# Query projection of a macaron attention block: fp32r hi/lo parts replaced by scaled f16 hi/lo parts

## The chip, the cores and the metric

The kernel runs on one core of a Trainium2 chip. The metric is the device time of one execution in microseconds. The kernel before has a median of 848.93 us over three runs (848.09 to 849.24).

A core has five engines that run their own instruction streams: TensorE (PE, with its weight loads listed apart as PEld), VectorE (DVE), ScalarE (ACT), GpSimd (POOL) and SyncE (SP), which only issues DMAs here. The streams meet through semaphores: an instruction can wait until a semaphore has reached a value, and can raise one when it ends.

## The reference: what is computed

A block of three residual layers over x of shape (32, 256, 128), that is 8192 tokens of 128 channels, in fp32:

```python
x = x + 0.5 * ffn(layernorm(x))
x = x + attention(layernorm(x))
x = x + 0.5 * ffn(layernorm(x))
```

The attention layer normalises again (rms_norm with gamma), projects to q, k and v for 16 heads of 64, and lets each block of 32 queries see its own block of 32 keys and the one before, with a causal window of 32. Each head's output is multiplied by a sigmoid gate and goes through W_out. The ffn is a token-shift mix, a sigmoid branch and a squared-relu branch. Its operands here matter little; what is changed lies in the attention layer, at the query projection and the scores:

```python
qkv = rms_norm(x, gamma) @ W_qkv
scores = einsum('bhnqd,bhnkd->bhnqk', q_blocks, k_context) / sqrt(64)
```

## The kernel before, in words

The kernel takes 512 tokens as a group; there are 16 groups. All of x stays in SBUF. A slot of the steady loop belongs to one group and has four quads (q = 0 to 3) of 128 tokens; `each_slot` writes out slots -1 to 15 for each engine. Every engine's order is written out by hand in the program text, and semaphores alone couple the engines.

Since q = z Wq and k = z Wk with z the normalised input, a head's scores are z (Wq Wk^T) z^T. The kernel computes the 128x128 product Wq Wk^T of each of the 16 heads once, in the prologue ("the fold", `folded_qk`, in four banks of PSUM), and then for each group and head t = fold^T z^T (`query_head`, lines 322 to 327), 128x512 numbers. The scores of a quad are then products of t with the turned z itself (`scores`, line 554).

The product of fold and z must be more exact than one pass of a reduced type allows, so both operands are split: a high part and a low part, the rest. `query_head` adds three matmuls, low fold by high z, high fold by low z, high by high. Before, the parts have the type fp32r. The fold's high part is written by ScalarE (`folded_out`, line 650), its low part by VectorE (`fold_low`, line 1009). The turned z is split once for a group by VectorE (`z_split`, lines 895 and 896). ScalarE takes each head's result out of PSUM into t (`query_out`, line 635): four heads in a quad, one in each of banks 2 to 5.

A quad on TensorE is, in order: the scores of the next quad (line 554), the spread of the softmax factor (372), the output product (379), the spread of the softmax shift (578), four query heads for a coming group (324 to 326), small units that depend on q (ffn products, lines 282 to 300, or transposes of z and y, line 275), the products of probabilities with z (396 and 401), further small units. The products write banks 2 to 5, so they wait until ScalarE has taken the four heads out of those banks.

A quad on ScalarE is: the normalisations of z and y (664; q = 2 and 3), the high part of the probabilities (671), the exponentials (781), in quads 0 and 3 a copy for the ffn's own split (612), the four heads (635), the turned z and y (622, 603), a tanh (618) in quads 1 and 3, the masks for the scores to come (763), and the products out of PSUM (676). The scores of the next quad are added on top of the masks, so TensorE's line 554 waits for line 763.

In the prologue ScalarE scales and turns out the weights, then normalises y of the second group (`act.activation(y[0]...)`, line 730), writes the fold's high parts for the first half (`folded_out(0)`), scales the v weights (640), and so on up to the turned z of group 0 (622). VectorE's `z_split(0)` and TensorE's first query head follow from that.

Of the kernel before, what the change touches and what calls it, by code (L numbers as in the profile page):

```python
# [5 lines left out]
TOKENS, DIM, HEADS, HEAD_DIM = 8192, 128, 16, 64  # L6
SEQ, WINDOW = 256, 32
GROUP = 512
# [41 lines left out]
def macaron(nc, x_in, gamma, w_qkv, w_gates, b_gates, w_out, w_r, w_k, w_v, mu_r, mu_k, consts, out):  # L50
# [8 lines left out]
    with ctx:  # L59
        def sb(name, shape, dtype=f32):  # L60
            return ctx.enter_context(nc.sbuf_tensor(name, shape, dtype))

        def sem(name):
            return ctx.enter_context(nc.semaphore(name))
# [12 lines left out]
        wg = sb("wg", [128, 32])  # L77
        fold_qk = [sb(n, [128, HEADS, 128], f32r) for n in ("fold_qk_hi", "fold_qk_lo")]
        fold_vo = sb("fold_vo", [128, HEADS, 128])
# [8 lines left out]
        z_prev = [sb(f"z_prev{i}", [128, TILES, 2, DIM], f16) for i in range(2)]  # L88
        zT_hi = sb("zT_hi", [128, GROUP], f32r)
        zT_lo = sb("zT_lo", [128, GROUP], f32r)  # L90
        z = sb("z", [128, TILES, DIM])
# [73 lines left out]
        s_wkhi, s_wklo = sem("s_wkhi"), sem("s_wklo")  # L165
        s_khi, s_klo = ([sem(f"{n}{i + 1}") for i in range(2)] for n in ("s_khi", "s_klo"))
        s_link, s_store = sem("s_link"), sem("s_store")

# [31 lines left out]
        def fold_heads(dst, odd, hb):  # L200
            return dst[:, 8 * hb + odd:8 * hb + odd + 7:2, :]
# [54 lines left out]
        def _(pe):  # L256
# [203 lines left out]
            def prologue():  # L460
# [17 lines left out]
                folded_qk(0)  # L478
                folded_qk(1)
                turn(6, y[0], s_yTp[0], 2, s_y[0], s_yT[0])  # L480
                stay_awake(7, 5)
# [110 lines left out]
        def _(act):  # L592
# [40 lines left out]
            def query_out(bank, gg, h):  # L633
                act.wait_ge(s_t, HEADS * gg + h + 1)
                act.activation(t[gg % 2][:, h, :], ps[:, bank, :], ACT.Copy).then_inc(s_tev, 1)  # L635

# [10 lines left out]
            def folded_out(hb):  # L647
                act.wait_ge(s_fold, hb + 1)
                for odd in range(2):
                    act.activation(fold_heads(fold_qk[0], odd, hb), fold_bank(2 * odd + hb), ACT.Copy  # L650
                                   ).then_inc(s_foldhi, 1)

# [60 lines left out]
            def prologue():  # L713
# [12 lines left out]
                weights_out(2)  # L726
                weights_out(3)
                act.wait_ge(s_norm1, 1)
                for i in range(TILES):
# [89 lines left out]
        def _(dve):  # L819
# [15 lines left out]
            for i in range(2):  # L835
                dve.memset(zT[i][:, 0:WINDOW], 0.0)
                dve.memset(z_prev[i][0:32, 0:1, :, :], 0.0)
                dve.memset(yT[i][:, :, 0:1], 0.0)
            dve.memset(wg[:, HEADS:], 0.0)
            dve.memset(zeros[:, :], 0.0)  # L840
            dve.memset(mean_var[:, :, :], 1.0).then_inc(s_pad, 1)
# [51 lines left out]
            def z_split(gg):  # L893
                dve.wait_ge(s_zT, gg + 1)
                together(link(dve.tensor_copy(zT_hi[:, :], zT[gg % 2][:, WINDOW:])))
                dve.tensor_tensor(zT_lo[:, :], zT[gg % 2][:, WINDOW:], zT_hi[:, :].bitcast(f32), ALU.subtract  # L896
                                  ).then_inc(s_zsplit, 1)
# [89 lines left out]
            def prologue():  # L987
# [17 lines left out]
                def fold_low(n):  # L1005

                    hb, odd = n // 2, n % 2
                    dve.wait_ge(s_foldhi, n + 1)
                    dve.tensor_tensor(fold_heads(fold_qk[1], odd, hb), fold_bank(2 * odd + hb),
                                      fold_heads(fold_qk[0], odd, hb).bitcast(f32), ALU.subtract).then_inc(s_foldlo, 1)  # L1010

# [25 lines left out]
                together(link(moments(2, 0, range(TILES))))  # L1037
                together(link(aggregates(2)))
                together(linked(scale_and_bias(8, 12)))
                normalised(2, z, 0, s_z)  # L1040
# [247 lines left out]
```

## Time and profile before

| What | Value |
|---|---|
| median of the runs, lowest, highest | 848.93 us, 848.09, 849.24 |
| the profiled execution's own time | 849.89 us |
| its span, first to last instruction | 848.1 us |
| TensorE busy | 822.7 us, 97% of the span |
| VectorE busy | 729.5 us, 86% |
| ScalarE busy | 636.4 us, 75% |
| GpSimd busy | 131.8 us, 16% |
| mean granted TensorE clock | 0.992 of full speed |
| chain that ended last | PE 69%, DVE 17%, ACT 11% of the span |

How to read it: the busy shares say who works most, not who sets the end. The chain that ended last is followed back from the last instruction, at each step to what released it; where it passes through DVE and ACT, these engines set the time and TensorE is kept waiting or only just keeps up. Durations of matmuls overlap in the trace, so the cost of one is read from the distance between starts. In rows of the timeline a group of consecutive like instructions is one row, with the time from the first start to the last end.

### The profile page before, as it was taken

The numbers are of one execution on the slowest core, as the hardware profiler recorded it, in microseconds if no ns is written. First come the engines' busy times: TensorE is split into PE (matmuls) and PEld (weight loads), VectorE is DVE, ScalarE is ACT, GpSimd is POOL, SyncE is SP. The second block draws the span as 40 slices with busy tenths as digits, with TensorE's granted clock in tenths as the row PEclk, the third lists the DMA queues.
The fourth block names the chain that finished last, engine by engine and source line by source line (L and its number), as shares of the span: only waits on it lengthen the run. The fifth ranks groups of instructions, "written<-read, shape, count | busy, mean of one in ns | idle before, by whom it ended". The sixth has DMA issues, their size and how long they took to land.

```text
span 848.1 us, 17629 instructions
## 1 busy us (share of the span) xinstructions
PE 822.7 (97%) x6633; PEld 585.7 (69%) x6635; DVE 729.5 (86%) x2177; ACT 636.4 (75%) x1262; POOL 131.8 (16%) x118
## 2 busy tenths in 40 slices
PE   8989999999999999999999999999999999999877
PEld 5757666776777677677777667767776776676555
DVE  6888898988889898888989888898888888887886
ACT  5658779687877968787796877779687777866552
POOL 0010101212122121212212121221212122010100
PEclk9999999999999999999999999999999999999989
DMA  9200000000000000000000000000000000000000
GB/s 268 81 26 1 25 2 17 9 14 26 14 25 2 25 13 14 26 13 26 2 20 19 14 25 14 26 1 15 25 14 25 14 26 1 21 18 13 1 13 26
DMA packets 19300, 20.30 MB, mean 24 GB/s; under 512 B 2064, under 2 KB 13328, under 8 KB 19216
## 3 DMA queue, kind: packets, MB, share of 16 engines
q1 hardware_dynamic: 18640, 19.17, 7.2%
q8 instruction: 53, 0.87, 0.4%
q14 instruction: 31, 0.25, 0.1%
q10 hardware_dynamic: 576, 0.01, 0.0%
HBM read 6.85 MB, written 4.19 MB: 13 GB/s over the span
## 4 chain that ended last, share of the span: by engine, by line
PE 69%; DVE 17%; ACT 11%; issue 1%; DMA 0%; POOL 0%; DVEq 0%; ACTq 0%
PE ps L379 20%; PE ps L554 11%; PE ps L300 6%; PE ps L396 5%; PE ps L324 5%; PE ps L325 5%; PE ps L326 5%; ACT t L635 4%; DVE m_half L1122 3%; ACT P_hi L671 3%; PE ps L578 2%; PE ps L401 2%; PE ps L372 2%; ACT P L781 2%; DVE shift_rows L1131 2%
## 5 line engine op out<-in xcount | busy, mean ns | idle before, releaser
L379 PE MATMUL ps<-fold_vo,U 128*128 128x128 f32 x2048 | 243.0, 277 | 0.0
L379 PEld LDWEIGHTS ps<-fold_vo,U 128*128 128x128 f32 x2048 | 238.4, 193 | 6.6 <-issue 3.5
L671 ACT ACTIVATE P_hi<-P 128x512 f16<-128x512 f32 x128 | 78.5, 631 | 118.1 <-DVE P L912 116.7
L676 ACT ACTIVATE U<-ps 128x512 f32<-128x512 f32 x256 | 132.3, 616 | 19.4 <-PE ps L401 19.4
L635 ACT ACTIVATE t<-ps 128x512 f32<-128x512 f32 x256 | 140.3, 606 | 7.5 <-PE ps L326 2.5
L1122 DVE TRANSPOSE_TENSOR_REDUCE m_half<-ps 128x16 f32<-128x512 f32 x128 | 89.5, 710 | 43.6 <-PE ps L554 36.1
L554 PE MATMUL ps<-t,zT 128*32 128x512 f32 x1024 | 124.4, 603 | 1.3 <-ACT ps L763 0.6
L324 PE MATMUL ps<-zT_hi,fold_qk_lo 128*128 128x512 f32 x256 | 101.2, 395 | 0.8 <-DVE zT_lo L896 0.8
L325 PE MATMUL ps<-zT_lo,fold_qk_hi 128*128 128x512 f32 x256 | 101.0, 394 | 0.0
L326 PE MATMUL ps<-zT_hi,fold_qk_hi 128*128 128x512 f32 x256 | 100.9, 394 | 0.0
L916 DVE TENSOR_TENSOR P_lo<-P,P_hi 128x1024 f16<-128x1024 f32 x64 | 78.1, 1221 | 24.8 <-ACT P_hi L671 24.8
L1141 DVE TRANSPOSE_TENSOR_REDUCE d_half<-P 128x16 f32<-128x512 f32 x128 | 82.9, 686 | 0.0
L912 DVE TENSOR_TENSOR P<-P,ps 128x512 f32<-128x512 f32 x128 | 81.8, 680 | 0.9 <-PE ps L372 0.9
L781 ACT ACTIVATE P<-ps 128x512 f32<-128x512 f32 x128 | 69.2, 593 | 14.7 <-PE ps L578 13.8
L763 ACT ACTIVATE ps<-cst 128x512 f32<-128x512 f32 x126 | 71.1, 611 | 0.0
L1208 POOL TENSOR_TENSOR xk<-yT 128x512 f32<-128x512 f32 x29 | 30.1, 1040 | 244.2 <-DVE zT_lo L896 145.6
L554 PEld LDWEIGHTS ps<-t,zT 128*32 128x32 f32 x1024 | 27.0, 110 | 59.4 <-issue 51.2
L1224 POOL TENSOR_TENSOR x<-x,tanh_r 128x512 f32<-128x512 f32 x28 | 35.6, 1273 | 183.6 <-DVE nbias L872 139.3
L1213 POOL TENSOR_TENSOR xk_lo<-xk,xk_hi 128x512 fp32r<-128x512 f32 x27 | 34.6, 1280 | 154.1 <-DVE x L920 154.1
L324 PEld LDWEIGHTS ps<-zT_hi,fold_qk_lo 128*128 128x128 f32 x256 | 48.4, 189 | 13.4 <-issue 1.0
L325 PEld LDWEIGHTS ps<-zT_lo,fold_qk_hi 128*128 128x128 f32 x256 | 48.3, 189 | 11.1
L326 PEld LDWEIGHTS ps<-zT_hi,fold_qk_hi 128*128 128x128 f32 x256 | 48.3, 189 | 10.7
(136 smaller groups left out, 1261.7 us busy)
## 6 DMA issues: line engine op xcount, KB each, us to landing
z_own<-z_parts SPq DMA_DIRECT2D x16, 256.0 KB, 2.3
out_dram<-x SPq DMA_DIRECT2D x15, 256.0 KB, 2.3
z_prev<-z_parts SPq DMA_DIRECT2D x16, 192.0 KB, 2.6
t<-in_L_attn_W_qkv_dram SPq DMA_DIRECT2D x3, 512.0 KB, 5.9
z_prev<-z_parts SPq DMA_DIRECT2D x16, 48.0 KB, 2.2
x<-in_L_attn_x_dram SPq DMA_DIRECT2D x2, 256.0 KB, 3.2
t<-in_L_attn_W_out_dram SPq DMA_DIRECT2D x1, 512.0 KB, 8.2
cst<-in_constants_dram SPq DMA_DIRECT2D x1, 280.0 KB, 6.2
```

Of the source, the lines that this page charges most:

```text
L324: mm(ps[:, bank, :], fold_qk[1][:, h, :], zT_hi[:, :], start=True, stop=False)
L325: mm(ps[:, bank, :], fold_qk[0][:, h, :], zT_lo[:, :], start=False, stop=False)
L326: mm(ps[:, bank, :], fold_qk[0][:, h, :], zT_hi[:, :], start=False, stop=True).then_inc(s_t, 1)
L379: op = mm(ps[:, bank, 0:128], U[:, h, :, :].rearrange("p b q -> p (b q)"), fold_vo[:, h, :], start=(h == 0), stop=(h == HEADS - 1))
L554: op = mm(S[32 * j:32 * j + 32, i, :], zT[own][:, keys:keys + 32], t[own][:, :, 32 * b:32 * b + 32], start=False, stop=True, skip_group_ch ...
L635: act.activation(t[gg % 2][:, h, :], ps[:, bank, :], ACT.Copy).then_inc(s_tev, 1)
L671: act.activation(P_hi[:, i, :], P[quad % 2][:, i, :], ACT.Copy).then_inc(s_phi, 1)
L676: act.activation(U[:, :, b, :], prod(b).rearrange("p (h q) -> p h q", q=WINDOW), ACT.Copy).then_inc(s_uev, 1)
L781: act.activation(P[(q + 1) % 2][:, i, :], S[:, i, :], ACT.Exp).then_inc(s_exp, 1)
L912: dve.tensor_tensor(half, half, ps[:, bank, :], ALU.mult).then_inc(s_pn, 1)
L1122: op = dve.tensor_reduce(m_half[:, HEADS * i:HEADS * i + HEADS], S[:, i, :].rearrange("p (h n) -> p h n", n=32), AX.X, ALU.max, negate=Tru ...
L1141: op = dve.tensor_reduce(d_half[:, HEADS * i:HEADS * i + HEADS], P[(q + 1) % 2][:, i, :].rearrange("p (h n) -> p h n", n=32), AX.X, ALU.ad ...
```

## The change

The four operand tiles (fold high and low, turned z high and low) get the type f16. f16 has a narrow exponent, so the fold is brought to a fixed size first. ScalarE squares the four banks of the fold and sums each row (`folded_squares`, four activations with an accumulated output, into tiles of the ffn that nobody reads yet). TensorE adds the partitions by one matmul with a tile of ones. VectorE reduces the four columns, forms about 2^14 divided by the root of the sum by integer arithmetic on its bits (`fold_scale`), and its reciprocal (`fold_unscale`). The fold's high part is written with `scale=fold_scale[:, 0:1]`, its low part by a scalar_tensor_tensor in place of a tensor_tensor. Each of the 256 evacuations of a head then multiplies by `fold_unscale[:, 0:1]`: a scale that is read from a column of 128 numbers in SBUF, where before it was the constant 1.

```diff
-        fold_qk = [sb(n, [128, HEADS, 128], f32r) for n in ("fold_qk_hi", "fold_qk_lo")]
+        fold_qk = [sb(n, [128, HEADS, 128], f16) for n in ("fold_qk_hi", "fold_qk_lo")]
...
-        zT_hi = sb("zT_hi", [128, GROUP], f32r)
-        zT_lo = sb("zT_lo", [128, GROUP], f32r)
+        zT_hi = sb("zT_hi", [128, GROUP], f16)
+        zT_lo = sb("zT_lo", [128, GROUP], f16)
...
                 folded_qk(1)
+                pe.wait_ge(s_squares, 4)
+                take(6)
+                mm(ps[:, 6, 0:4], ones[:, :], squares[:, :], start=True, stop=True).then_inc(s_squaresum, 1)
+                holder[6] = (s_scale, 1)
                 turn(6, y[0], s_yTp[0], 2, s_y[0], s_yT[0])
...
-                act.activation(t[gg % 2][:, h, :], ps[:, bank, :], ACT.Copy).then_inc(s_tev, 1)
+                act.activation(t[gg % 2][:, h, :], ps[:, bank, :], ACT.Copy, scale=fold_unscale[:, 0:1]).then_inc(s_tev, 1)
...
             def folded_out(hb):
                 act.wait_ge(s_fold, hb + 1)
+                act.wait_ge(s_scale, 1)
                 for odd in range(2):
-                    act.activation(fold_heads(fold_qk[0], odd, hb), fold_bank(2 * odd + hb), ACT.Copy
-                                   ).then_inc(s_foldhi, 1)
+                    act.activation(fold_heads(fold_qk[0], odd, hb), fold_bank(2 * odd + hb), ACT.Copy,
+                                   scale=fold_scale[:, 0:1]).then_inc(s_foldhi, 1)
+
+            def folded_squares(hb):
+                act.wait_ge(s_fold, hb + 1)
+                for odd in range(2):
+                    unread = (xr, xk, kact, tanh_r)[2 * hb + odd][1]
+                    act.activation(unread[:, :].rearrange("p (j c) -> p j c", c=128), fold_bank(2 * odd + hb), ACT.Square,
+                                   accum_out=squares[:, 2 * hb + odd:2 * hb + odd + 1]).then_inc(s_squares, 1)
...
                 weights_out(3)
+                folded_squares(0)
+                folded_squares(1)
                 act.wait_ge(s_norm1, 1)
...
-                    dve.tensor_tensor(fold_heads(fold_qk[1], odd, hb), fold_bank(2 * odd + hb),
-                                      fold_heads(fold_qk[0], odd, hb).bitcast(f32), ALU.subtract).then_inc(s_foldlo, 1)
+                    dve.scalar_tensor_tensor(
+                        fold_heads(fold_qk[1], odd, hb), fold_bank(2 * odd + hb), fold_scale[:, 0:1],
+                        fold_heads(fold_qk[0], odd, hb), ALU.mult, ALU.subtract).then_inc(s_foldlo, 1)
...
                 together(link(aggregates(2)))
+
+                dve.wait_ge(s_squaresum, 1)
+                together(link(dve.tensor_reduce(square_sum[:, :], ps[:, 6, 0:4], AX.X, ALU.add)))
+                together(link(dve.tensor_scalar(fold_scale[:, :].bitcast(i32), square_sum[:, :].bitcast(i32), -0.5,
+                                                float(0x5F3759DF + (14 << 23)), ALU.mult, ALU.add)))
+                dve.reciprocal(fold_unscale[:, :], fold_scale[:, :]).then_inc(s_scale, 1)
                 together(linked(scale_and_bias(8, 12)))
```

In the steady loop no instruction changes its place. In the prologue three engines get new ones. ScalarE before, in its prologue, from the last turned weights (t, line 644) over y of the second group, the fold's high parts and the v weights (t by gamma) to the turned z of group 0:

```order
L644 ACTIVATE t<-ps 128x512 x2
L730 ACTIVATE y<-x,nbias,nscale 128x128 x4
L650 ACTIVATE fold_qk_hi<-ps 128x4x128 x2
L603 ACTIVATE yT<-ps 128x2x256
L640 ACTIVATE t<-t,gam 128x1024
L650 ACTIVATE fold_qk_hi<-ps 128x4x128 x2
L644 ACTIVATE t<-ps 128x512 x2
L622 ACTIVATE zT<-ps 128x512
```

The same stretch of ScalarE now (the line numbers are those of the changed kernel):

```order
L653 ACTIVATE t<-ps 128x512 x2
L667 ACTIVATE xr,squares<-ps 128x512
L667 ACTIVATE xk,squares<-ps 128x512
L667 ACTIVATE kact,squares<-ps 128x512
L667 ACTIVATE tanh_r,squares<-ps 128x512
L749 ACTIVATE y<-x,nbias,nscale 128x128 x4
L660 ACTIVATE fold_qk_hi<-ps,fold_scale 128x4x128 x2
L612 ACTIVATE yT<-ps 128x2x256
L649 ACTIVATE t<-t,gam 128x1024
L660 ACTIVATE fold_qk_hi<-ps,fold_scale 128x4x128 x2
L653 ACTIVATE t<-ps 128x512 x2
L631 ACTIVATE zT<-ps 128x512
```

The four squares stand ahead of y, so y and all behind it move back; the order of the rest is the same. TensorE now, from the fold (line 346) to the turn of z (the four L280 with z); before, the row with squares and ones was not there and the others stood in this order:

```order
L346 MATMUL ps<-t 128x128 x16
L487 MATMUL ps<-squares,ones 128x4
L280 MATMUL ps<-cst,y 128x128 x4
L274 MATMUL ps<-zeros 128x512 x5
L339 MATMUL ps<-cst,t 128x128 x8
L274 MATMUL ps<-zeros 128x512 x5
L280 MATMUL ps<-cst,z 128x128 x4
```

The new matmul stands behind the fold and ahead of the turn of y, and waits for all four squares.

## Rows read from the trace of the kernel before

**Rows 1.** The page's first part: busy time, share of the span, instructions.

```profile
PE 822.7 (97%) x6633; PEld 585.7 (69%) x6635; DVE 729.5 (86%) x2177; ACT 636.4 (75%) x1262; POOL 131.8 (16%) x118
```

**Rows 2.** TensorE's timeline, one steady group: start us, us, engine, line, operation, tiles, count.

```profile
301.98 0.40 PE L324 MATMUL ps<-zT_hi,fold_qk_lo 128*128 128x512 f32 x1
...
304.75 1.05 PE L300 MATMUL ps<-ffn_wT,kact 128*128 128x128 f32 x8
305.74 0.39 PE L396 MATMUL ps<-P_hi,z_own 32*128 32x512 f16 x4
...
306.83 0.38 PE L401 MATMUL ps<-P_lo,z_prev 32*128 32x512 f16 x4
...
308.03 1.93 PE L554 MATMUL ps<-t,zT 128*32 128x512 f32 x16
...
320.52 1.92 PE L554 MATMUL ps<-t,zT 128*32 128x512 f32 x16
...
330.53 0.40 PE L396 MATMUL ps<-P_hi,z_own 32*128 32x512 f16 x4
...
332.42 1.92 PE L554 MATMUL ps<-t,zT 128*32 128x512 f32 x16
...
345.33 1.92 PE L554 MATMUL ps<-t,zT 128*32 128x512 f32 x16
...
355.31 0.39 PE L396 MATMUL ps<-P_hi,z_own 32*128 32x512 f16 x4
...
357.60 1.92 PE L554 MATMUL ps<-t,zT 128*32 128x512 f32 x16
```

**Rows 3.** The chain that ended last, quad 2 of that group: start us, us, what.

```profile
319.50 1.10 PE ps L300 x8
...
328.44 1.95 ACT t L635 x4
...
331.37 1.01 ACT ps L763 x2
```

**Rows 4.** Waits: who waited for whom, us in total, times, longest us.

```profile
PEld ps L554 <- ACT ps L763: 6.5, 16, 1.1
...
PE ps L578 <- DVE shift_rows L1131: 1.9, 1, 1.9
```

**Rows 5.** Groups by line: busy us, mean ns of one; idle before.

```profile
L635 ACT ACTIVATE t<-ps 128x512 f32<-128x512 f32 x256 | 140.3, 606 | 7.5 <-PE ps L326 2.5
...
L325 PEld LDWEIGHTS ps<-zT_lo,fold_qk_hi 128*128 128x128 f32 x256 | 48.3, 189 | 11.1
...
L269 PEld LDWEIGHTS ps<-zeros 128*128 128x128 bf16 x49 | 5.1, 106 | 6.9 <-issue 2.1 <-DVE mean_var L841 1.6
...
L715 ACT ACTIVATE ffn_wT<-ps 128x256 f32<-128x256 f32 x1 | 0.4, 383 | 2.3 <-PE ps L466 2.3
```

**Rows 6.** ScalarE's timeline, quad 1 and quad 0 of the steady loop.

```profile
315.21 2.63 ACT L635 ACTIVATE t<-ps 128x512 f32<-128x512 f32 x4
...
352.50 0.63 ACT L612 ACTIVATE xk_hi<-xk 128x512 fp32r<-128x512 f32 x1
353.02 2.10 ACT L635 ACTIVATE t<-ps 128x512 f32<-128x512 f32 x4
```

**Rows 7.** The timeline of the prologue, ScalarE and TensorE.

```profile
10.32 2.18 ACT L640 ACTIVATE t<-t,gam 128x1024 f32<-128x1024 f32 x2
...
15.36 1.08 ACT L644 ACTIVATE t<-ps 128x512 f32<-128x512 f32 x2
16.31 1.64 ACT L730 ACTIVATE y<-x,nbias,nscale 128x128 f32<-128x128 f32 x4
...
18.51 0.66 PE L275 MATMUL ps<-cst,y 128*128 128x128 f32 x4
...
24.32 0.60 ACT L622 ACTIVATE zT<-ps 128x512 f32<-128x512 f32 x1 [1.48 <-PE ps L275]
```

**Rows 8.** Stretches: length, busy PE, PEld, DVE, ACT, POOL; granted clock; DMA.

```profile
56.30:58.80 2.50, 2.50 (x6) 2.02 (x7) 2.50 (x7) 1.94 (x4) 1.04 (x1) 0.50 0.00 0
```

More of the change, by code:

```diff
@@ L77, in macaron @@
         wg = sb("wg", [128, 32])
-        fold_qk = [sb(n, [128, HEADS, 128], f32r) for n in ("fold_qk_hi", "fold_qk_lo")]
+        fold_qk = [sb(n, [128, HEADS, 128], f16) for n in ("fold_qk_hi", "fold_qk_lo")]
+        squares = sb("squares", [128, 4])
+        ones = sb("ones", [128, 128])
+        square_sum, fold_scale, fold_unscale = (sb(n, [128, 1]) for n in ("square_sum", "fold_scale", "fold_unscale"))
         fold_vo = sb("fold_vo", [128, HEADS, 128])
@@ L166, in macaron @@
         s_khi, s_klo = ([sem(f"{n}{i + 1}") for i in range(2)] for n in ("s_khi", "s_klo"))
+        s_squares, s_squaresum, s_scale = (sem(n) for n in ("s_squares", "s_squaresum", "s_scale"))
         s_link, s_store = sem("s_link"), sem("s_store")
@@ L839, in _ @@
             dve.memset(wg[:, HEADS:], 0.0)
+            dve.memset(ones[:, :], 1.0)
+            dve.memset(squares[:, :], 0.0)
             dve.memset(zeros[:, :], 0.0)
@@ L895, in z_split @@
                 together(link(dve.tensor_copy(zT_hi[:, :], zT[gg % 2][:, WINDOW:])))
-                dve.tensor_tensor(zT_lo[:, :], zT[gg % 2][:, WINDOW:], zT_hi[:, :].bitcast(f32), ALU.subtract
+                dve.tensor_tensor(zT_lo[:, :], zT[gg % 2][:, WINDOW:], zT_hi[:, :], ALU.subtract
                                   ).then_inc(s_zsplit, 1)
```

## The prediction

> **What bounds the kernel now.** I read the busy shares first, then TensorE's timeline of one steady group, then the chain that ended last, and then ScalarE's timeline beside it. TensorE is busy 97% of the span, ScalarE 75% [rows 1], which looks as if every nanosecond taken off a matmul came back. The timeline is finer. The scores (line 554) start at 308.03, 320.52, 332.42, 345.33 and 357.60 us [rows 2]; from one to the next is a quad: 12.49 (quad 1), 11.90 (quad 2), 12.91 (quad 3) and 12.27 us (quad 0), a group of 49.57 us. The groups between about 134 and 717 us repeat this within 0.05 us, twelve of them. In quads 0, 1 and 3 TensorE goes from one product to the next without a gap that an engine made. In quad 2 the chain leaves TensorE: line 300 ends at 320.60, then come VectorE's tanh_r and what follows on it, ScalarE's four heads at 328.44, the masks that end at 332.38, and 0.04 us later the scores [rows 3, 2]. TensorE's own work just fits into those 11.8 us; sixteen times its scores waited for the masks [rows 4]. So two engines are tied there, and the one that gets slower wins. The reader should see that a nearly full TensorE and a critical ScalarE go together.
>
> **The query matmuls.** Twelve of them run from 301.98 to 304.75 us, 0.231 us each [rows 2]. No full-size f16 matmul stands in the trace. The nearest are the probability products, four f16 matmuls of 512 columns side by side in four row groups: from the first such set at 305.74 to the sixth at 306.83 is 1.09 us, 0.218 us a set [rows 2]. I take 0.217: 0.014 us less, 0.17 us in a quad, and 768 x 0.014 = 10.8 us over the whole kernel if all of it came through. The bounds: 0 (the type gives nothing) and 0.014. A change of type between neighbouring matmuls may cost something; two are added in a quad (fp32r to f16 and f16 to f32). The step from the f32 product at 304.75 to the f16 one at 305.74 is 0.99 us where eight at the usual 0.111 would be 0.89 [rows 2], so at most 0.10 us a switch, and there the tile shape changes too. I take 0 and keep 0.10 for the range.
>
> The weight loads get shorter too: fp32r ones take 189 ns, bf16 ones 106 [rows 5]. If a load had to be waited for, a query matmul would cost at least 0.189 + 0.217 = 0.41 us; it costs 0.231 [rows 2], so the loads run beside the matmuls and their saving is worth nothing.
>
> The Trainium skill says otherwise in one place: "TensorE: Matmul & The Clock Gate", Part 3, "The mechanism", has loads overlap matmuls in flight only when the row group differs, and all query matmuls use the same full array. The spacing above contradicts it here. By that rule the 83 ns of each load would come back, a rival below.
>
> **The heads out of PSUM.** 256 activations get their scale from a column in SBUF instead of a constant. No row shows exactly that form. A constant-scale one takes 606 ns at 512 elements and 383 at 256, 0.87 ns an element [rows 5]. In a row they start 0.48 us apart (two in 1.08 us, line 644) [rows 7], and one that reads SBUF and writes SBUF is followed 0.52 us after its start (line 612, 352.50 to 353.02) [rows 6]. At 1024 elements that would be 0.52 + 0.45 = 0.97 us. The activations with gamma as a column scale start 2.18 - 1.14 = 1.04 us apart [rows 7]: 0.07 more. The normalisations have two columns, scale and bias: four in 1.64 us [rows 7], 0.38 us apart, where 128 elements without columns would be 0.52 - 0.33 = 0.19: 0.19 for two, 0.095 for one. I take 0.09 us a head, as spacing and not only as latency, because both groups show it between starts. Bounds: 0 (latency alone) and 0.10. 256 x 0.09 is 23 us of ScalarE; what counts is where it falls.
>
> The Trainium skill, "ScalarE: Activation LUTs", section "What ACT_TABLE_LOAD costs", gives about 93 ns for each column operand. That rule speaks against the change, and the trace agrees with it at 0.07 to 0.095 us.
>
> **The four quads.** Quad 2: ScalarE works without a break from the exponentials to the masks, so its four heads make the chain 4 x 0.09 = 0.36 us longer and TensorE waits: +0.36, and the 0.17 us of the matmuls is not seen. Its products also wait for the fourth head: 328.44 + 1.95 = 330.39, products at 330.53 [rows 3, 2], so the hand-over costs about 0.1 us.
>
> Quad 0: ScalarE has line 612 ahead of the heads, so these go at its own pace from 353.02, and the last ends at 355.12 [rows 6]. TensorE's products, which need the banks, start at 355.31 [rows 2]. With the change the last head ends at 355.12 + 0.36 = 355.48, products at 355.58; TensorE would have been there at 355.31 - 0.17 = 355.14. So +0.27 instead of -0.17.
>
> Quad 1: the heads take 2.63 us for four [rows 6], so TensorE paces them. The last head's end moves by -0.17 + 0.09 and still lies just ahead of where TensorE wants the banks: -0.15. Quad 3 has line 612, but eight products and four transposes behind the heads cover it: also -0.15.
>
> A group: 0.36 + 0.27 - 0.15 - 0.15 = +0.33 us; twelve of them +4.0. At the ends (slots 0, 1 and 14), where the ScalarE copy or the other units are missing, the quads sum to about -0.4. The steady loop: **+3.6 us**.
>
> **The prologue.** The fold's matmuls are done when TensorE turns y, at 18.51 us. Before, ScalarE was through line 730 by 17.95 (16.31 + 1.64) and the turned z was there at 24.92 (24.32 + 0.60) [rows 7]. Now the squares start at about 17.85, when the first half of the fold is ready. Four at 0.48 end at about 19.9. They stand ahead of y: y 19.9 to 21.5. The sum of squares is on TensorE at about 20.0 to 20.2, then three small VectorE operations of about 0.2 us to 20.8. They delay VectorE's statistics of z by about 0.9, which stays hidden: the scale is ready before y is done. Two high parts to 22.6, the turned y to 23.1, the v weights with gamma (1.04) to 24.2, two high parts to 25.3, two turned weights to 26.3. TensorE turns the v weights from 24.2, fills up with five dummies (0.216 each) to 26.3 and turns z to 27.0; ScalarE has the turned z at 27.6. That is +2.7 us, and all that follows (z_split, the first head) waits for it. An accumulated square may cost more than a plain copy: 0 to 0.2 us each, which I put at 0.1, +0.4. TensorE is nearly idle from 18.5 to 21.5 now. In quad 0 of the first slot TensorE waited 1.9 us for line 578's rows [rows 4], and in the stretch after it the granted clock was 0.50, the 1.2 GHz level [rows 8]. At that level the 8 transposes, 5 dummies and 4 turns above take about 2 us more; I give it one in two, +1.0. The 48 heads' matmuls of the prologue give back no more than 0.3, since VectorE's chain to z of the second group is as late. The prologue: **+3.8 us**, bounds 2.3 and 5.5.
>
> The other edits cost nothing: the split of z (same shapes, VectorE waits there for TensorE anyway), the low part of the fold (a multiply more in the same pass, ahead of the turned z), two small memsets while x is loaded.
>
> **The sum.** 849.9 of the profiled execution + 3.6 + 3.8 = 857.3. The median of the runs is 1.0 below that execution, so **856.3 us**.
>
> **The rivals.** (a) ScalarE does not become the bound: the column operand only lengthens latency, or the tie in quad 2 has slack. Then quads 0, 1 and 3 give 0.17 each, 46 of them 7.8 us, against 3.3 of the prologue: 844.4. For it: in quads 1 and 3 ScalarE waits for others. Against it: the spacing of lines 640 and 730, and the chain through ScalarE. (b) The steady loop cancels (quad 0 keeps TensorE's pace, 0.36 - 3 x 0.12 = 0 a group) and the prologue stays at the high clock: 848.9 + 2.7 = 851.6. (c) Type switches cost 0.10 each, two in each of 30 TensorE-bound quads: +6, 862. (d) The change does not do what it says: f16 streams no faster than fp32r. Then quads 1 and 3 gain nothing: twelve groups at 0.63 us are 7.6, with the prologue's 3.8 and nothing given back 860.5. For it: both types stream 512 columns in one pass. Against it: 0.218 beside 0.231. (e) Loads not hidden before: 768 x 0.083 = 64 us less, 785; the spacing speaks against it.
>
> **How the numbers follow.** The forecast has 0.56, (a) 0.12, (b) 0.14, (c) 0.10, (d) 0.07, (e) 0.01. Within 0.2% (847.2 to 850.6, about what a measurement of this kernel can tell from no change) lie the low edges of (b) and of the forecast, 0.07. Faster: (a) and (e), 0.13. Slower: 0.80. The range is 849 to 862: it reaches (b) and (c) and leaves out (a) and the far end of (c) and (d). The switch at 0.10 and the cold clock together would go beyond it.
>
> **What would show it.** Query matmuls 0.217 us apart; heads 0.09 us longer and, in quads 0 and 2, 0.57 to 0.59 us apart. Quads of about 12.34, 12.26, 12.76 and 12.54 us (1, 2, 3, 0). In quad 0, products waiting for the last head; in quad 2, the scores waiting longer for the masks. The turned z of group 0 at about 28 to 29 us, and perhaps a low clock from about 21 us. The forecast is wrong if quad 2 stays at 11.9 or gets shorter (a), or if the step from the heads to the next f32 product is longer than a matmul (c).

## The result and the profile after

The changed kernel takes 857.24 us (median of four runs, 857.12 to 857.53), the kernel before 849.09 (four runs beside it). The ratio is 1.0097, with a 95% interval of 1.0084 to 1.0111: slower by about 8 us. The forecast was 856.3 us, with a range of 849 to 862.

The profiled execution took 857.12 us, with a span of 855.3, against 849.89 and 848.1 before. The page's first part, and the groups of the heads and the query matmuls (busy us, mean ns of one, idle before):

```profile
PE 815.0 (95%) x6635; PEld 514.9 (60%) x6637; DVE 729.8 (85%) x2182; ACT 655.5 (77%) x1270; POOL 131.7 (15%) x118
...
L644 ACT ACTIVATE t<-ps,fold_unscale 128x512 f32<-128x512 f32 x256 | 158.0, 699 | 2.2 <-PE ps L331 2.0
...
L330 PEld LDWEIGHTS ps<-zT_lo,fold_qk_hi 128*128 128x128 f16 x256 | 25.4, 99 | 22.9 <-issue 0.6
```

TensorE has 7.7 us less to do and the kernel is 8 us slower [rows 1]. ScalarE has 19 us more. A head out of PSUM takes 699 ns instead of 606 [rows 5]. The weight load halved, 99 ns from 189, and nothing came back for it.

TensorE's timeline of one steady group of the changed kernel: the scores that bound the quads (from one to the next are quads 1, 2, 3 and 0), the first products of quads 2, 3 and 0, and, in quad 3, the first and the fourth query matmul.

```profile
313.09 1.92 PE L563 MATMUL ps<-t,zT 128*32 128x512 f32 x16
...
325.46 1.93 PE L563 MATMUL ps<-t,zT 128*32 128x512 f32 x16
...
335.83 0.40 PE L401 MATMUL ps<-P_hi,z_own 32*128 32x512 f16 x4 [0.50 <-ACT t L644]
...
337.72 1.92 PE L563 MATMUL ps<-t,zT 128*32 128x512 f32 x16
...
344.16 0.39 PE L329 MATMUL ps<-zT_hi,fold_qk_lo 128*128 128x512 f16 x1
...
344.82 0.38 PE L329 MATMUL ps<-zT_hi,fold_qk_lo 128*128 128x512 f16 x1
...
348.19 0.40 PE L401 MATMUL ps<-P_hi,z_own 32*128 32x512 f16 x4
...
350.48 1.92 PE L563 MATMUL ps<-t,zT 128*32 128x512 f32 x16
...
360.76 0.40 PE L401 MATMUL ps<-P_hi,z_own 32*128 32x512 f16 x4 [0.36 <-ACT t L644]
...
363.06 1.92 PE L563 MATMUL ps<-t,zT 128*32 128x512 f32 x16
```

The two brackets are new: in quads 2 and 0 TensorE stands idle for 0.50 and 0.36 us until ScalarE has taken the fourth head out of its bank. From the first to the fourth query matmul it is 0.66 us here (344.16 to 344.82), and over the steady loop they start 0.217 us apart; before it was 0.231 [rows 2].

The quads of the steady loop, in us, from one start of the scores to the next:

| Quad | before [rows 2] | forecast | after |
|---|---|---|---|
| 1 | 12.49 | 12.34 | 12.36 |
| 2 | 11.90 | 12.26 | 12.26 |
| 3 | 12.91 | 12.76 | 12.76 |
| 0 | 12.27 | 12.54 | 12.58 |
| group | 49.57 | 49.90 | 49.97 |

Who waited for whom (us in total, times, longest), first the line of the kernel before, then two of the changed kernel:

```profile
PE ps L396 <- ACT t L635: 3.9, 6, 0.8
```

```profile
PE ps L401 <- ACT t L644: 16.4, 31, 1.4
PEld ps L563 <- ACT ps L782: 6.5, 16, 1.1
```

The products waited 16.4 us for heads in 31 places, 3.9 us in 6 places before. What the scores waited for the masks is the same as before, 6.5 us in 16 places [rows 4]: in quad 2 TensorE's new idle time lies at the products, ahead of the scores. The chain that ended last, quad 2 of the same group, in order of time, shows ScalarE's part of the chain:

```profile
332.40 0.97 ACT P L800 x2
333.37 2.31 ACT t L644 x4
335.68 0.49 ACT zT L631
336.17 0.49 ACT yT L612
336.65 1.02 ACT ps L782 x2
337.67 0.04 issue
337.72 1.92 PE ps L563 x16
```

The four heads take 2.31 us of the chain, 1.95 before [rows 3]: 0.36 more, and the quad is 0.36 longer.

The prologue of the changed kernel, its timeline on ScalarE and TensorE:

```profile
17.52 0.60 ACT L667 ACTIVATE xr<-ps 128x512 f32<-128x512 f32 x1 [1.29 <-PE ps L346]
...
18.02 0.20 ACT L667 ACTIVATION_READ_ACCUMULATOR xr<-ps 128x1 f32 x1
...
18.11 0.59 ACT L667 ACTIVATE xk<-ps 128x512 f32<-128x512 f32 x1
...
19.82 1.65 ACT L749 ACTIVATE y<-x,nbias,nscale 128x128 f32<-128x128 f32 x4
...
24.20 1.73 PE L339 MATMUL ps<-cst,t 128*128 128x128 f32 x8
...
27.48 0.60 ACT L631 ACTIVATE zT<-ps 128x512 f32<-128x512 f32 x1 [0.92 <-PE ps L280]
```

The turned z of group 0 is there at 28.08, before at 24.92 [rows 7]: 3.16 us later. The first scores of the kernel start 3.07 us later; before and after:

```profile
43.91 1.93 PE L554 MATMUL ps<-t,zT 128*32 128x512 f32 x16
```

```profile
46.98 1.92 PE L563 MATMUL ps<-t,zT 128*32 128x512 f32 x16
```

The whole span grew by 7.2 us, so about 4.1 are left for the steady loop with its ends. That figure is too small for what the loop costs, because the two executions differ in their last quad. Its first two microseconds (the granted clock stands third from the end of the row) and the scores at its two ends, before and after:

```profile
797.48:799.48 2.00, 2.00 (x13) 0.60 (x16) 1.08 (x3) 1.22 (x3) 0.00 (x0) 0.50 0.00 0
797.48 3.17 PE L554 MATMUL ps<-t,zT 128*32 128x512 f32 x16
808.44 1.92 PE L554 MATMUL ps<-t,zT 128*32 128x512 f32 x16
```

```profile
806.10:808.10 2.00, 2.00 (x18) 0.56 (x18) 1.86 (x6) 1.51 (x4) 0.00 (x0) 1.00 0.00 0
806.10 1.92 PE L563 MATMUL ps<-t,zT 128*32 128x512 f32 x16
815.80 1.92 PE L563 MATMUL ps<-t,zT 128*32 128x512 f32 x16
```

It took 10.96 us before, at a granted clock of 0.50, and 9.70 us after, at 1.00. Without these 1.26 us the loop with its ends costs about 5.4 us. The medians say nearly the same: 8.2 us in all, less 3.1 for the prologue, is 5.1.

### The profile page after: what moved, and what is told of

Its sections match the earlier page's. It is cut to its first block, busy times and chain, and to the rows that moved or that the text cites. A ratio compares the mean times of both kernels' runs of the same rounds, so it can differ in the third digit from the quotient of the medians.

```text
span 855.3 us, 17650 instructions
## 1 busy us (share of the span) xinstructions
PE 815.0 (95%) x6635; PEld 514.9 (60%) x6637; DVE 729.8 (85%) x2182; ACT 655.5 (77%) x1270; POOL 131.7 (15%) x118
## 4 chain that ended last, share of the span: by engine, by line
PE 60%; ACT 19%; DVE 19%; issue 2%; DMA 0%; DVEq 0%; ACTq 0%
PE ps L384 19%; PE ps L563 10%; ACT t L644 8%; PE ps L401 5%; PE ps L305 5%; ACT P L800 4%; PE ps L329 3%; ACT P_hi L688 3%; DVE m_half L1150 3%; PE ps L331 3%; PE ps L330 3%; PE ps L406 2%; PE ps L377 2%; PE ps L587 2%; DVE shift_rows L1159 2%
## 5 line engine op out<-in xcount | busy, mean ns | idle before, releaser
L644 ACT ACTIVATE t<-ps,fold_unscale 128x512 f32<-128x512 f32 x256 | 158.0, 699 | 2.2 <-PE ps L331 2.0
L329 PE MATMUL ps<-zT_hi,fold_qk_lo 128*128 128x512 f16 x256 | 98.5, 385 | 0.8 <-DVE zT_lo L917 0.8
L330 PE MATMUL ps<-zT_lo,fold_qk_hi 128*128 128x512 f16 x256 | 97.5, 381 | 0.0
L331 PE MATMUL ps<-zT_hi,fold_qk_hi 128*128 128x512 f16 x256 | 97.5, 381 | 0.0
L401 PE MATMUL ps<-P_hi,z_own 32*128 32x512 f16 x512 | 50.7, 378 | 16.7 <-ACT t L644 16.4
L401 PE MATMUL ps<-P_hi,z_prev 32*128 32x512 f16 x512 | 50.6, 374 | 0.0
L1246 POOL TENSOR_TENSOR kact<-kact 128x512 f32<-128x512 f32 x30 | 31.2, 1040 | 123.3 <-DVE shift_rows L1159 101.8
```

Of the source, the lines that this page charges most:

```text
L329: mm(ps[:, bank, :], fold_qk[1][:, h, :], zT_hi[:, :], start=True, stop=False)
L330: mm(ps[:, bank, :], fold_qk[0][:, h, :], zT_lo[:, :], start=False, stop=False)
L331: mm(ps[:, bank, :], fold_qk[0][:, h, :], zT_hi[:, :], start=False, stop=True).then_inc(s_t, 1)
L401: mm(prod(b), sides[i][r, q, low, :], P_hi[r, i, :], start=(low == 0 and i == 0), stop=False)
L644: act.activation(t[gg % 2][:, h, :], ps[:, bank, :], ACT.Copy, scale=fold_unscale[:, 0:1]).then_inc(s_tev, 1)
```

## The experiments

Theory A is that of the prediction: each column operand slows ScalarE's pace by 0.09 us, which costs where ScalarE's four heads are on the chain; f16 matmuls by themselves gain; the prologue is a separate cost. Theory B is the rival that the f16 operands themselves cost. Each time is a median, beside runs of the kernel before on the same chip (medians 848.85 to 849.17 us); the first eight experiments ran on one chip, the last three on another.

### The column taken away: a constant scale on the heads

```diff
-                act.activation(t[gg % 2][:, h, :], ps[:, bank, :], ACT.Copy, scale=fold_unscale[:, 0:1]).then_inc(s_tev, 1)
+                act.activation(t[gg % 2][:, h, :], ps[:, bank, :], ACT.Copy, scale=1 / 2821.0).then_inc(s_tev, 1)
```

> The changed kernel, but the 256 evacuations of heads take a constant scale (1/2821, near the fold's own scale) instead of the column; everything else of the change stays. Theory A (the column operand on ScalarE costs the steady loop, f16 itself gains): quads 1, 2, 3, 0 of 12.32, 11.90, 12.74, 12.20 us, a group of 49.16 against 49.97 of the changed kernel and 49.57 before; 848.9 + 3.1 (prologue) - 5.9 = about 846. Theory B (the f16 operands themselves cost, by switches of type or weight loads, and the column is free): the group stays at 49.97, about 857.

846.61 us; ratio 0.9965 (0.9949 to 0.9982). Quads 12.31, 11.90, 12.76, 12.20, group 49.17. With all else of the change in place, 10.6 us went with the column; twelve groups that are 0.80 us shorter are 9.6 of them. The nine runs of this kernel spread from 843.4 to 849.1 us, so the 10.6 is good to about 1.4. Theory B is out: f16 operands cost nothing that shows.

### The column alone: fp32r parts, a column of ones

```diff
+        one = sb("one", [128, 1])
...
+            dve.memset(one[:, :], 1.0)
...
-                act.activation(t[gg % 2][:, h, :], ps[:, bank, :], ACT.Copy).then_inc(s_tev, 1)
+                act.activation(t[gg % 2][:, h, :], ps[:, bank, :], ACT.Copy, scale=one[:, 0:1]).then_inc(s_tev, 1)
```

> The kernel before (fp32r parts, no squares, no scaled fold), with a column of ones as the scale of the 256 evacuations. Theory A: the matmuls keep 0.231 us, quads 1, 2, 3, 0 of 12.52, 12.26, 12.91, 12.57 us, a group of 50.26 (+0.69), in all +8 to +9: about 857.5. Theory B: the column is free, 848.9.

857.06 us; 1.0093 (1.0078 to 1.0108). Quads 12.50, 12.26, 12.89, 12.55. The kernel before, with nothing of the change but a multiplication by 1 from a column, is as slow as the changed kernel. That the two times are the same is chance: the changed kernel also has what f16 gives back and the prologue's delay, and these about cancel. Its groups by line and its scores:

```profile
L636 ACT ACTIVATE t<-ps,one 128x512 f32<-128x512 f32 x256 | 160.8, 698 | 2.2 <-PE ps L327 2.1
```

```profile
322.94 1.92 PE L555 MATMUL ps<-t,zT 128*32 128x512 f32 x16
335.20 1.92 PE L555 MATMUL ps<-t,zT 128*32 128x512 f32 x16
348.09 1.92 PE L555 MATMUL ps<-t,zT 128*32 128x512 f32 x16
360.64 1.92 PE L555 MATMUL ps<-t,zT 128*32 128x512 f32 x16
```

From the first to the second is quad 2, 12.26 us, as in the changed kernel, though its matmuls are the slow ones: in that quad TensorE does not decide.

### f16 with fixed scales

```diff
-                    act.activation(fold_heads(fold_qk[0], odd, hb), fold_bank(2 * odd + hb), ACT.Copy
-                                   ).then_inc(s_foldhi, 1)
+                    act.activation(fold_heads(fold_qk[0], odd, hb), fold_bank(2 * odd + hb), ACT.Copy,
+                                   scale=2.0 ** 11).then_inc(s_foldhi, 1)
...
-                act.activation(t[gg % 2][:, h, :], ps[:, bank, :], ACT.Copy).then_inc(s_tev, 1)
+                act.activation(t[gg % 2][:, h, :], ps[:, bank, :], ACT.Copy, scale=2.0 ** -11).then_inc(s_tev, 1)
```

> f16 parts as in the change, but the fold is scaled by the constant 2^11 and the heads by the constant 2^-11: no squares, no sum, no column, the prologue in the order of before. Theory A: the group 49.16, the prologue of before less about 0.2: 848.9 - 5.9 - 0.1 = about 843, faster than both kernels. Theory B: group 49.97, prologue free: about 854.

843.10 us; 0.9929 (0.9913 to 0.9944): the fastest of all. Its quads are 12.31, 11.89, 12.76, 12.20. The power of two fits this fold (the root of its sum of squares is 5.8), where the change's scale is made from the fold itself. Taken one after the other, the steps are: f16 alone -5.8, the prologue +3.5 (846.61 - 843.10), the column +10.6. That they sum to the measured change proves nothing, since they are differences between neighbours in one row of medians. In another order they have other sizes: the column first, on fp32r, is +8.2 (857.06), and f16 and the prologue together then +0.2. So the parts depend on each other: f16 takes 0.40 us off a group without the column (49.57 to 49.17) and 0.23 with it (50.20 to 49.97).

### The prologue alone

The changed kernel with the four operand tiles as fp32r again and the constant scale on the heads:

```diff
-        fold_qk = [sb(n, [128, HEADS, 128], f16) for n in ("fold_qk_hi", "fold_qk_lo")]
+        fold_qk = [sb(n, [128, HEADS, 128], f32r) for n in ("fold_qk_hi", "fold_qk_lo")]
...
-        zT_hi = sb("zT_hi", [128, GROUP], f16)
-        zT_lo = sb("zT_lo", [128, GROUP], f16)
+        zT_hi = sb("zT_hi", [128, GROUP], f32r)
+        zT_lo = sb("zT_lo", [128, GROUP], f32r)
```

> The change's prologue alone (squares, sum, scaled fold), with fp32r parts as before and a constant scale on the heads. Both theories: the steady group of before, 49.57 us. Theory A: the first query head starts 3.2 us later than before (26.16), all else moves along: about 852.1. A third theory C, that the prologue's delay is absorbed in the first slots because VectorE's own chain is late there: under 850.

854.58 us; 1.0060 (1.0041 to 1.0079; five runs, 852.15 to 855.91), 2.5 above what was expected. Theory C is out: the delay is not absorbed. The runs differ by the granted clock: the two with a mean of 0.994 took 852.15 and 852.16, those at 0.987 to 0.990 took 854.6 to 855.9. In the profiled one (0.987) the first scores were 3.8 us late, and the last quad took 12.18 us at a granted clock of 0.50 over its first 4 us, where the execution before had 10.96. The spacing of the fp32r matmuls of 0.233 us (below) makes the group 49.65 instead of 49.57, 1 us over twelve groups. So the run shows that the prologue's delay reaches the end of the kernel; its size of about 3 us rests on the first scores, not on this median.

### The prologue in another order

```diff
-                folded_squares(0)
-                folded_squares(1)
                 act.wait_ge(s_norm1, 1)
...
                 op.then_inc(s_y[0], 1)
-                folded_out(0)
+                folded_squares(0)
+                folded_squares(1)
+                scaled_weights(2)
                 act.wait_ge(s_mix[0], 1)
                 turned(6, 0, 1)
-                scaled_weights(2)
+                folded_out(0)
                 folded_out(1)
```

On TensorE the matmul of the sum moves behind the turn of y and its dummies, and from bank 6 to bank 7.

> The changed kernel with another order in the prologue: on ScalarE y of the second group first, then the four squares, the v weights, the turned y, and only then the fold's high parts, so that the sum and the scale on TensorE and VectorE run beside the v weights; on TensorE the sum's matmul after the turn of y and its dummies. Theory A (the prologue's 3.1 us are the squares ahead of y and of the weights, plus a low clock while TensorE waits): the turned z of group 0 by 26.0 us in place of 28.1, the first head 2 us earlier, the group 49.97 as in the change: about 855.2. Theory D (the delay is VectorE's wait for the sum, 0.9 us, and stays): no gain over 0.3 us, 857.

855.43 us; 1.0071 (1.0056 to 1.0086), 1.8 less than the change. The turned z is there at 26.31 (25.71 + 0.60), the first head at 27.55 instead of 29.32, and the group stays 49.97. So about 1.8 of the prologue's 3.1 us were order and clock (this execution held a granted clock of 1.00 there), and theory D, that VectorE's wait set all of the delay, is out. But 1.3 us are left when the first scores start (45.21 against 43.91), and these are VectorE's wait. The chain that ended last, from the last square to the turned z, with VectorE's wait in its timeline; behind it the turn of z before:

```profile
19.70 0.59 ACT tanh_r L667 x2
...
20.33 0.40 PE ps L489 x2
...
23.84 1.13 DVE z L1012 x4
...
25.02 0.67 PE ps L280 x4
25.71 0.61 ACT zT L631
```

```profile
20.82 0.16 DVE L1063 TENSOR_REDUCE square_sum<-ps 128x1 f32<-128x4 f32 x1 [1.37 <-PE ps L489]
```

```profile
23.63 0.66 PE L275 MATMUL ps<-cst,z 128*128 128x128 f32 x4 [0.51 <-DVE z L991]
```

VectorE stands still for 1.37 us until the sum is there, its z comes that much later, and z is turned at 25.02 instead of 23.63. In the changed kernel the same wait (1.26 us) is hidden behind the later path through ScalarE and TensorE. An order in which VectorE makes z first and the scale behind it was not tried.

### The scale taken off in the exponentials

```diff
-                act.activation(t[gg % 2][:, h, :], ps[:, bank, :], ACT.Copy, scale=fold_unscale[:, 0:1]).then_inc(s_tev, 1)
+                act.activation(t[gg % 2][:, h, :], ps[:, bank, :], ACT.Copy).then_inc(s_tev, 1)
...
-                            act.activation(P[(q + 1) % 2][:, i, :], S[:, i, :], ACT.Exp).then_inc(s_exp, 1)
+                            act.activation(P[(q + 1) % 2][:, i, :], S[:, i, :], ACT.Exp, scale=fold_unscale[:, 0:1]).then_inc(s_exp, 1)
```

> The changed kernel, but the scale is taken off in the exponentials (two in a quad, column as scale) and the 256 evacuations of heads have the constant 1. Theory A (each column operand costs 0.09 us where ScalarE is the chain): quad 2 at 12.26 - 0.18 = 12.08, quad 0 at 12.57 - 0.18 = 12.39, quads 1 and 3 at 12.32 and 12.76; group 49.55, in all 5 less than the change: about 852. Theory B (the column is free): as the change, 857.

851.17 us; 1.0022 (1.0012 to 1.0032). Quads 12.32, 12.09, 12.76, 12.37. The exponential takes 681 ns instead of 591. Two columns in a quad cost 0.19 us over none in quad 2, four cost 0.36: the cost goes with their number.

### Dummies while the squares are awaited

```diff
+                stay_awake(7, 7)
                 pe.wait_ge(s_squares, 4)
```

> The changed kernel with seven dummy matmuls of 512 columns on TensorE ahead of its wait for the squares. Theory A: the granted clock stays at 1.00 from 21.5 to 25.5 us (0.58 in the change), the eight transposes behind the v weights take 0.87 us in place of 1.71, so the first head comes 0.8 to 0.9 us earlier: about 856.4. If the low clock does not come from TensorE's idling there, nothing changes: 857.2.

856.85 us; 1.0090 (1.0075 to 1.0105). From 21.5 to 25.5 us, the granted clock stands third from the end of the row; first the changed kernel, then this one:

```profile
21.50:25.50 4.00, 3.85 (x14) 2.34 (x16) 3.62 (x17) 3.95 (x7) 0.74 (x1) 0.58 0.94 260
```

```profile
21.50:25.50 4.00, 2.81 (x18) 1.90 (x19) 3.59 (x18) 4.00 (x8) 0.50 (x1) 1.00 0.97 267
```

The first head came at 28.91 instead of 29.32, 0.4 us earlier and not 0.8 to 0.9: from the eight transposes to the next dummies it is 1.57 us in the one (24.20 to 25.77) and 0.93 in the other, 0.64 less, but this execution was already 0.24 us later at the first square (17.76 against 17.52). The medians differ by 0.4 us, about as much as such runs differ among themselves. And the profiled execution of the run with the exponentials, which has the gap and no dummies, had a clock of 1.00 there too. So the low clock occurred in three of five profiled executions with the gap (0.58, 0.64, 0.67) and is not settled by this run as the gap's doing. It is worth less than 1 us.

### A second column on each head

```diff
-                act.activation(t[gg % 2][:, h, :], ps[:, bank, :], ACT.Copy, scale=fold_unscale[:, 0:1]).then_inc(s_tev, 1)
+                act.activation(t[gg % 2][:, h, :], ps[:, bank, :], ACT.Identity, scale=fold_unscale[:, 0:1],
+                               bias=nought[:, 0:1]).then_inc(s_tev, 1)
```

> The changed kernel with a second column on each evacuation of a head (bias, all zeros; Identity in place of Copy). Theory A (0.09 us of ScalarE's pace for each column): heads 0.18 us above the constant form, quad 2 at 12.63, quad 0 at 12.94, and now quads 1 and 3 bound by ScalarE too at about 12.65 and 13.13; group about 51.35, +1.4 on the change: about 874. Theory E (a column costs once, for fetching any): as the change, 857.

876.19 us; 1.0317 (1.0300 to 1.0335). Quads 12.59, 12.64, 13.12, 12.95, group 51.30. The groups by line and the waits of this kernel:

```profile
L645 ACT ACTIVATE t<-ps,nought,fold_unscale 128x512 f32<-128x512 f32 x256 | 178.6, 792 | 1.7 <-PE ps L332 1.7
```

```profile
PE ps L402 <- ACT t L645: 35.2, 59, 1.7
```

606, 699 and 792 ns for none, one and two columns: 93 ns for each. The second step also changes the function from Copy to Identity. Two rows of this run speak against a price of the function: an Identity with two columns takes 498 ns at 128 elements, a Copy without a column 319, a difference of 179 ns or 90 for each column.

```profile
L751 ACT ACTIVATE y<-x,nbias,nscale 128x128 f32<-128x128 f32 x4 | 1.6, 498 | 0.0
...
L771 ACT ACTIVATE wk_hi<-ffn_wT 128x128 fp32r<-128x128 f32 x1 | 0.3, 319 | 0.0
```

The products now wait in 59 of the 60 quads that have heads; with one column it was 31. That is the dose that theory A wanted: quads 1 and 3, which one column left to TensorE, are ScalarE's with two. Theory E, one cost for any column, is out. That the step from one column to two costs 19 us and the first cost 10.6 follows from it: the slack of quads 1 and 3 can be spent only once.

### Both savings together

The reordered prologue and the scale in the exponentials, both edits as above.

> The reordered prologue and the scale taken off in the exponentials, together. Theory A (the two costs are separate and add): 857.2 - 1.8 - 6.0 = about 849.4, as the kernel before. If they shared one cause, about 851.

849.49 us; 1.0005 (0.9996 to 1.0014): the same time as the kernel before. The two costs add.

### The scale on the keys

```diff
-                act.activation(zT[gg % 2][:, WINDOW:], ps[:, bank, :], ACT.Copy).then_inc(s_zT, 1)
+                act.activation(zT[gg % 2][:, WINDOW:], ps[:, bank, :], ACT.Copy, scale=fold_unscale[:, 0:1]).then_inc(s_zT, 1)
...
-                together(link(dve.tensor_copy(zT_hi[:, :], zT[gg % 2][:, WINDOW:])))
-                dve.tensor_tensor(zT_lo[:, :], zT[gg % 2][:, WINDOW:], zT_hi[:, :], ALU.subtract
-                                  ).then_inc(s_zsplit, 1)
+                together(link(dve.tensor_scalar(zT_hi[:, :], zT[gg % 2][:, WINDOW:], fold_scale[:, 0:1], None, ALU.mult)))
+                dve.scalar_tensor_tensor(zT_lo[:, :], zT[gg % 2][:, WINDOW:], fold_scale[:, 0:1], zT_hi[:, :],
+                                         ALU.mult, ALU.subtract).then_inc(s_zsplit, 1)
```

The heads are evacuated by a plain copy, the gate weights are multiplied by the scale once, and the prologue is the reordered one.

> The scale is still made on the chip, the prologue is the reordered one, but no head and no exponential carries a column: the turned z, which is also the keys, is evacuated with the unscale column (one activation of a group in place of sixteen), VectorE multiplies it back by the scale in the two passes that split it, and the gate weights take the scale once. Theory A: quad 2 at 11.90 + 0.09 = 11.99, the others as with a constant scale (12.32, 12.76, 12.20), group 49.27; 846.6 - 1.8 + 1.1 = about 846, below the kernel before. Theory B (f16 operands cost): 855.

845.68 us; 0.9952 (0.9938 to 0.9965). Quads 12.31, 11.98 to 12.00, 12.77, 12.19, group 49.26. This version keeps the scale made on the chip and is faster than both kernels: one column in a group instead of sixteen. Three of its scores in a row (TensorE's timeline) bound quads 2 and 3:

```profile
320.84 1.92 PE L563 MATMUL ps<-t,zT 128*32 128x512 f32 x16
...
332.82 1.92 PE L563 MATMUL ps<-t,zT 128*32 128x512 f32 x16
...
345.59 1.92 PE L563 MATMUL ps<-t,zT 128*32 128x512 f32 x16
```

### Where the tiles lie

The kernel before with one tile of 128x1 more:

```diff
         gate_bias = sb("gate_bias", [128, 1])
+        one = sb("one", [128, 1])
...
+            dve.memset(one[:, :], 1.0)
```

> The kernel before with one more tile of 128x1 in SBUF ahead of the fold, written once and never read, which moves the tiles behind it. In the run with a column on fp32r heads, which had such a tile, the fp32r matmuls were 0.228 us apart, not 0.231. If that comes from where the tiles lie, here too 0.228, and about 1 us less than before, 848. If it came from the column's slower pace of heads, 0.231 and 848.9.

847.29 us; 0.9983 (0.9974 to 0.9992). The fp32r matmuls were 0.2293 us apart on average, 0.2305 before. The time was expected at 848, and the spacing moved by only half of what was expected. It takes only 0.02 to 0.03 us off a group (49.55 against 49.57), 0.3 us over twelve. The first head also came 0.4 us earlier (25.75 against 26.16). The rest of the 1.6 us is not explained; in the profiled execution the last quad took 9.71 us instead of 10.96, which is the clock and not the tile.

## Why the prediction was right, and where steps of it missed

**The bound.** The reading that ScalarE and TensorE are tied in quad 2 held: the quad lengthened by exactly the four heads' extra time. One sign did not come: the scores did not wait longer for the masks (6.5 us in 16 places before and after). The wait appeared one step earlier, at the products.

**The query matmuls.** Forecast 0.217 us apart, measured 0.217. Type switches, kept at up to 0.10 us each for the range, cost nothing visible: with a constant scale quad 1 shortened by 0.18 us, no less than the 12 x 0.014 = 0.17 of the matmuls. So rivals (c) and (d) fell. (The terms given for (d) sum to 860.3, not 860.5.) The full gain of f16 was 5.8 us and not the 10.8 of 768 matmuls, since even without a column quad 2 gains nothing and quad 0 only 0.07: there ScalarE's heads are as late as TensorE (with the constant scale they end at 354.23 + 2.06 = 356.29, and the products start at 356.44).

**The weight loads.** 99 ns instead of 189, without effect. The matmuls start 0.2305 us apart with the long loads and 0.2169 with the short ones, far less than load and matmul together; rival (e) fell. The rule of the Trainium skill, "TensorE: Matmul & The Clock Gate", Part 3, "The mechanism", that loads overlap matmuls in flight only with another row group, does not hold for these full-array matmuls. The same section also lets a load go ahead when it goes to the background weight buffer, and the spacing would fit that; no run here shows where a load goes.

**The column.** Forecast 0.09 us as spacing; 93 ns in the durations, 0.36 us for four on the chain. The trace agrees with the 93 ns of the Trainium skill, "ScalarE: Activation LUTs", "What ACT_TABLE_LOAD costs", and the second column confirms that they add. Rival (a) fell, and with quad 0 at +0.31 us so did (b), which wanted that quad to keep TensorE's pace.

**The quads.** Within 0.04 us each. The mis-sized terms: quad 0 costs 0.31 us where 0.27 was forecast, quad 1 gains 0.13 and not 0.15. The group cost 0.40 us, not 0.33: over twelve groups 4.8 us, 0.8 more than in the sum.

**The ends.** This step missed in its sign. The slots at the two ends were put at -0.4 us together. In the profiled executions the loop with its ends grew by 4.1 us (7.2 - 3.07), but 1.26 us of low clock in the last quad lengthened only the execution before. Without it the growth is 5.4, so the ends cost about 0.6. The first eight quads alone went from 90.22 to 90.87 us (43.91 to 134.13 before, 46.98 to 137.85 after): the fifth of them took 12.45 and then 12.77, the eighth 11.99 and then 12.39, about as much more as a quad pays for four heads. The steady loop is the term that was too small, 5.4 us against 3.6.

**The prologue.** Forecast 3.8, measured 3.1. The path was right (squares ahead of y, v weights, turned z by 28.1), the accumulated squares cost 0.09 us each for reading the accumulator, as put at 0.1. The 0.7 us too much has several parts. The low clock was put at "about 2 us more", one in two, so at 1.0. The clock did fall from about 21.5 us in the profiled execution, but it cost only 0.64 us, on the transposes of the v weights; the dummies and the turn of z behind them ran at the full clock again. The squares began at 17.52 us, not 17.85, partly because the fold's matmuls started 0.20 us sooner in this execution (16.32 against 16.52), and the steps from there to the turned z took about 0.2 us less than was added up. The f16 heads gave back 0.1 us before the first scores, not 0.3, which works the other way.

**The sum.** 856.3 against 857.2. The loop was put 1.8 us too low and the prologue 0.7 too high, and these misses partly cancel; that the number came within 1 us is in part luck. The profiled execution alone would hide it: the forecast for it was 857.3 and it took 857.12, but the execution before, from which the sum starts, had the 1.26 us of low clock in it and the one after had not. That would also account for the 1.0 us by which the one before lay above its median, where the one after did not (857.12 and 857.24).

## What to carry to other kernels

A scale or bias that comes from a column costs ScalarE about 93 ns for each activation here, and it costs the kernel that wherever ScalarE's work is on the chain, as in quads 2 and 0; the same factor, put on an operand that is written once a group, costs one sixteenth. When TensorE shows 97% busy, look in each stage for the engine that is tied with it: a saving counts only in the stages where it has no tie (here 5.8 of 10.8 us), and a loss counts at once in those where it has. A new reduction in a prologue belongs behind the work that others wait for, beside a long operation that does not need it; the wait for its result should stand behind what the others want from the waiting engine (in the reordered run that wait was the 1.3 us that stayed).

## What the runs showed that was not expected

The spacing of fp32r matmuls of 512 columns depends on something outside them: 0.2305 us before, 0.2293 with one tile of 128x1 more, 0.2282 with that tile as a column operand, 0.2331 in the prologue run with its extra tiles. f16 matmuls held 0.2167 to 0.2169 in all nine kernels that have them. That one small tile moved it points to where the tiles lie, but which placement does it was not tried.

The kernel with the constant scale varied more than the others (nine runs, 843.4 to 849.1 us), and its time followed its mean granted clock: 843.4 at 0.998, 849.1 at 0.988. Part of it is the last quad: in its first microseconds the granted clock was down at 0.50 in seven of the thirteen profiled executions, where it took 10.44 to 12.18 us, and it stayed at 1.00 in the other six, where it took 9.70 or 9.71. What makes an execution lose the clock stays open.
